# First stage of a gated two-layer kernel: first norm folded into the scores, second norm on ScalarE, a new order of the pieces

### What is the reference?

```python
def _L0_xattn_ref(b, h, W_b):
    hW = jnp.einsum('bqd,de->bqe', h, W_b[0])
    scores = jnp.einsum('bqe,bke->bqk', hW, b)
    attn = jax.nn.softmax(scores, axis=-1)
    return jnp.einsum('bqk,bkd->bqd', attn, b)
...
# x: (4, 512, 128), ctx_1024: (4, 77, 128)
x = x + jnp.tanh(g_xattn[0]) * _L0_xattn_ref(ctx_1024, _layernorm(x), L0_xattn_W_b)
# quantised to 8 bits by the largest |layernorm(x)| of the whole tensor:
x = x + jnp.tanh(g_ffn[0]) * _L0_ffn_ref(_layernorm(x), ...)
x = x + jnp.tanh(g_xattn[1]) * _L1_xattn_ref(_layernorm(x), ctx_1024, ctx_1024, mask, ...)
x = x + jnp.tanh(g_ffn[1]) * _L1_ffn_ref(_layernorm(x), ...)   # 8 experts, top 2
```

### What was edited?

The first norm is no longer applied to x. Each row of `wbT` has its mean subtracted (`centre`), so that a constant added to a row of x drops out of the scores, and x is transposed as it is loaded. The scores are then short of the factor 1/sigma, which `exp` takes as its per-row scale, and the negated row maximum is multiplied by it. `exp` also writes the row sums through its accumulator. The second norm is one ScalarE activation for each tile, x times 1/sigma plus a shift of minus mean times 1/sigma; GpSimd works out the shift for blocks 0 to 2, DVE for block 3. A table load (set 18) is written by hand behind the last exp. The order of the pieces is new on all engines. Lines that only rename semaphores, move the zeroing and the gates into functions, or shift an index are left out.

```diff
                 ins.then_inc(rstd_ready, 1)
                 pool.wait_ge(rstd_ready, turn_)
-            for n in rsqrt_turns[0:NB - 1]:
-                rsqrt(n)
+            def second_shift(b):
+                link(pool.tensor_scalar(rtp[:], mv[:, NB + b, :, 0], -1.0, None, ALU.mult))
+                pool.tensor_tensor(shift[:, b, :], rtp[:], rstd[:, NB + b, :], ALU.mult).then_inc(shift_ready, 1)
+                pool.wait_ge(shift_ready, b + 1)
+            for b in range(NB - 1):
+                rsqrt(NB + b)
+                second_shift(b)
             pool.wait_ge(gu_psum, 1)
...
             def A1(b):
                 act.wait_ge(nmA_ready, b + 1)
                 for j in range(TB):
-                    ins = act.activation(pA[:, b, j, :], sbank(b)[:, j * KS:(j + 1) * KS], ACT.Exp, bias=nmA[:, b, j:j + 1])
+                    ins = act.activation(pA[:, b, j, :], sbank(b)[:, j * KS:(j + 1) * KS], ACT.Exp, bias=nmA[:, b, j:j + 1],
+                                         scale=rstd[:, b, j:j + 1], accum_out=sumA[:, b, j:j + 1])
                 ins.then_inc(pA_ready, 1)
             def A2(b):
...
                     act.wait_ge(oA_psum, b - 1)
                 act.activation(pTA[:, b % 2, :], bank[2][0:KS, :], ACT.Copy).then_inc(pTA_ready, 1)
-            def weights_B():
+            def A4(b):
+                if b < NB - 1:
+                    act.wait_ge(shift_ready, b + 1)
+                else:
+                    act.wait_ge(last_shift, 1)
+                if b >= 2:
+                    act.wait_ge(hT_psum, NB + b - 1)
+                    act.wait_ge(amx_done, b - 1)
+                for j in range(TB):
+                    ins = act.activation(h[:, b % 2, j, :], xs[:, b * TB + j, :], ACT.Identity, bias=shift[:, b, j:j + 1],
+                                         scale=rstd[:, NB + b, j:j + 1])
+                ins.then_inc(h_ready, 1)
+            def A5(b):
+                copy_hT(NB + b, h2T[:, b, :])
+            def weights_B1():
                 act.wait_ge(wq8_ready, 1)
                 act.activation(wqb[:], wq8[:], ACT.Copy)
                 act.activation(wdb[:], wd8[:], ACT.Copy).then_inc(wq_ready, 1)
+            def weights_B2():
                 act.wait_ge(wT_psum, 1)
                 act.wait_ge(wdrow_psum, 1)
                 act.activation(wguT[:].rearrange("p c f -> p (c f)"), wide[:, 1, :].bitcast(BF16)[:, 0:2 * NF * P], ACT.Copy)
...
                 act.wait_ge(kv_psum, 2)
                 act.activation(va[:], wide[0:KS, 3, :].rearrange("p (b d) -> p b d", b=NB), ACT.Copy).then_inc(va_ready, 1)
+            zeros()
             A0(0)
+            copy_mA()
             A0(1)
+            gates()
+            A0(2)
             A1(0)
-            A0(2)
             A2(0)
             A1(1)
             A0(3)
             A2(1)
             A1(2)
+            A2(2)
             A1(3)
-            weights_B()
-            A2(2)
-            copy_hT(NB, h2T[:, 0, :])
+            act.add_instruction(mybir.InstLoadActFuncSet(name=nc.get_next_instruction_name(), act_func_set_id=18, ins=[], outs=[],
+                                                         engine=mybir.EngineType.Activation))
+            A4(0)
             A2(3)
-            copy_hT(NB + 1, h2T[:, 1, :])
+            weights_B1()
+            A4(1)
+            A5(0)
+            weights_B2()
+            A5(1)
+            A4(2)
+            A4(3)
+            A5(2)
+            A5(3)
             weights_C()
-            for b in range(2, NB):
-                copy_hT(NB + b, h2T[:, b, :])
             for b in range(NB):
                 act.wait_ge(h8_ready, b + 1)
...
         @block.tensor
         def _(pe):
             def transpose_h(n, src):
-                pe.wait_ge(h_ready, n + 1)
+                if n < NB:
+                    pe.wait_ge(ld_x[n], 16)
+                else:
+                    pe.wait_ge(h_ready, n - NB + 1)
                 if n >= 1:
                     pe.wait_ge(hT_ready, n)
                 for j in range(TB):
...
                 for i in range(count):
                     pe.matmul(wide[:, 0, 0:P], identb[:], identb[:])
-            keep_warm(36)
-            pe.wait_ge(ld_ctx, 32)
-            pe.matmul(wide[:, 1, 0:NB * KS], wbT_s[:], ctxT_s[:]).then_inc(mA_psum, 1)
-            keep_warm(36)
-            def A0(n):
+            keep_warm(44)
+            def keys_A():
+                pe.wait_ge(wb_centred, 1)
+                pe.matmul(wide[:, 1, 0:NB * KS], wbT_s[:], ctxT_s[:]).then_inc(mA_psum, 1)
+            def A0(b):
                 keep_warm(WARM)
-                transpose_h(n, h[:, n % 2])
+                transpose_h(b, xb(b))
+            def A4(b):
+                keep_warm(WARM)
+                transpose_h(NB + b, h[:, b % 2])
             def A1(b):
                 keep_warm(WARM)
...
                 ins.then_inc(kv_psum, 1)
             A0(0)
+            keys_A()
             A0(1)
             A1(0)
+            A0(2)
             A1(1)
-            A0(2)
+            A0(3)
             A2(0)
             A1(2)
             A3(0)
-            A0(3)
+            A1(3)
             A2(1)
-            A1(3)
             A3(1)
-            weights_B()
             A2(2)
             A3(2)
-            A0(NB)
             A2(3)
+            A4(0)
             A3(3)
-            A0(NB + 1)
+            weights_B()
+            A4(1)
             weights_C()
-            A0(NB + 2)
-            A0(NB + 3)
+            A4(2)
+            A4(3)
             def column_max(k):
...
             def bn_sum(n, j):
                 return dve.bn_aggr(mv[:, n, j, :], st[:, n % NB, j, :])
-            def stats(n, over=None):
+            def stats(n):
                 for j in range(TB):
                     ins = bn_stat(n, j)
...
                     ins = bn_sum(n, j)
                 if own_rsqrt(n):
                     link(ins)
-                    rsqrt(mv[:, n, :, 1], rstd[:, n, :], rv[:, 0], rt[:, 0], over)
+                    rsqrt(mv[:, n, :, 1], rstd[:, n, :], rv[:, 0], rt[:, 0])
                 else:
                     ins.then_inc(stats_ready, 1)
-            def pair_stats(n):
+            def first_stats():
                 for k in range(2):
                     for j in range(TB):
-                        if n == 0 and j == 0:
+                        if j == 0:
                             dve.wait_ge(ld_x[k], 16)
-                        ins = bn_stat(n + k, j)
+                        ins = bn_stat(k, j)
                 link(ins)
+                pair_sums(0)
             def pair_sums(n):
                 for k in range(2):
...
                 for j in range(TB):
                     ins = normal(n, j, dst)
                 ins.then_inc(h_ready, 1)
-                dve.wait_ge(h_ready, n + 1)
+                dve.wait_ge(h_ready, n - NB + 1)
+            def centre():
+                dve.wait_ge(ld_ctx, 32)
+                link(dve.bn_stats(stw[:], wbT_s[:]))
+                link(dve.bn_aggr(mvw[:], stw[:]))
+                dve.tensor_scalar(wbT_s[:], wbT_s[:], mvw[:, 0:1], None, ALU.subtract).then_inc(wb_centred, 1)
             def A1(b):
                 dve.wait_ge(sA_psum, b + 1)
-                dve.tensor_reduce(nmA[:, b, :], sbank(b)[:, 0:TB * KS].rearrange("p (j k) -> p j k", k=KS), AX.X, ALU.max,
-                                  negate=True).then_inc(nmA_ready, 1)
+                link(dve.tensor_reduce(nmA[:, b, :], sbank(b)[:, 0:TB * KS].rearrange("p (j k) -> p j k", k=KS), AX.X, ALU.max,
+                                       negate=True))
+                dve.tensor_tensor(nmA[:, b, :], nmA[:, b, :], rstd[:, b, :], ALU.mult).then_inc(nmA_ready, 1)
             def A2(b):
                 dve.wait_ge(pA_ready, b + 1)
-                link(dve.tensor_reduce(sumA[:, b, :], pA[:, b], AX.X, ALU.add))
                 link(dve.reciprocal(rA[:, b, :], sumA[:, b, :]))
                 if b == 0:
                     dve.wait_ge(gates_ready, 1)
                 link(dve.tensor_scalar(rA[:, b, :], rA[:, b, :], th[:, 0:1], None, ALU.mult))
-            def A3(b, over=None):
+            def A3(b):
                 dve.wait_ge(oA_psum, b + 1)
                 for j in range(TB):
                     t = b * TB + j
...
                                                    in1=xs[:, t, :], op0=ALU.mult, op1=ALU.add)
                 ins.then_inc(xA_ready, 1)
                 dve.wait_ge(xA_ready, b + 1)
-                stats(NB + b, over)
+            def shift_of_last():
+                b = NB - 1
+                dve.scalar_tensor_tensor(out=shift[:, b, :], in0=mv[:, NB + b, :, 0], scalar=-1.0, in1=rstd[:, NB + b, :],
+                                         op0=ALU.mult, op1=ALU.mult).then_inc(last_shift, 1)
             def A4(b):
-                if b != NB - 2:
-                    normalise(NB + b, h[:, b % 2])
```

(74 more changed lines are left out.)

### What did one profiled run look like?

One profiled execution on the slowest core, in us unless ns is written; L12 is line 12 of the kernel. 1 busy time (PEld: TensorE's weight loads), 2 busy tenths in 40 slices (PEclk: granted clock), 3 DMA queues, 4 the chain that ended last, 5 costly groups with the idle time before them and its releaser, 6 DMA issues.

```text
span 364.8 us, 6350 instructions
## 1 busy us (share of the span) xinstructions
PE 266.3 (73%) x2078; PEld 188.2 (52%) x2091; DVE 213.8 (59%) x727; ACT 126.0 (35%) x286; POOL 114.0 (31%) x248
## 2 busy tenths in 40 slices
PE   7695834627766988986976879376967879899920
PEld 7584721106332233434433435376857869899910
DVE  4796875878863240562467268878394635444415
ACT  4163137425122225124331453322323334444400
POOL 4015307403730000020003715236607773434420
PEclk9896755555998899996999899658898999999975
DMA  7100002998510000000000101581661297874028
GB/s 202 52 2 0 1 4 66 344 353 292 127 37 0 0 2 0 2 0 2 0 2 0 52 16 34 191 274 39 221 203 55 70 345 252 257 210 122 31 73 272
DMA packets 31342, 38.34 MB, mean 105 GB/s; under 512 B 8606, under 2 KB 22421, under 8 KB 31311
## 3 DMA queue, kind: packets, MB, share of 16 engines
q1 hardware_dynamic: 24000, 22.02, 20.4%
q0 software_dynamic: 4160, 13.98, 10.9%
q10 hardware_dynamic: 3151, 1.96, 1.7%
HBM read 22.76 MB, written 15.47 MB: 105 GB/s over the span
## 4 chain that ended last, share of the span: by engine, by line
PE 45%; DVE 28%; ACT 7%; issue 6%; POOL 5%; DMA 5%; SPq 2%; POOLq 0%; DVEq 0%; ACTq 0%
PE wide L1009 13%; PE bank L1018 3%; DVE mC L1274 2%; PE duo L1018 2%; DVE st L1066 2%; PE wide L882 2%; DMA xs<-in_x 2%; ACT space L570 2%; DMA space<-expert_out 2%; PE duo L994 2%; DVE space L1255 2%; PE bank L903 2%; PE duo L886 2%; PE wide L886 1%; PE bank L906 1%
## 5 line engine op out<-in xcount | busy, mean ns | idle before, releaser
L1009 PE MATMUL wide<-space,w1r 128*128 128x128 f32 x468 | 63.9, 291 | 0.0
L1009 PEld LDWEIGHTS wide<-space,w1r 128*128 128x128 f32 x468 | 60.3, 206 | 0.1
L441 POOL DMA_INDIRECT expert_out<-space x39 | 38.3, 981 | 39.4 <-ACT space L648 35.4
L382 POOL TENSOR_SCALAR rvp<-mv 128x4 f32<-128x4 f32 x10 | 2.8, 277 | 140.6 <-DVE mv L1069 140.2
L1453 DVE SCALAR_TENSOR_TENSOR space<-space,wide 128x384 f32<-128x384 f32 x39 | 21.6, 553 | 42.3 <-ACT space L641 42.2
L430 POOL DMA_INDIRECT expert_rows<-pay,slot x32 | 30.9, 967 | 31.4 <-DVE slot L1385 21.9
L1274 DVE TENSOR_REDUCE mC<-wide 128x8 f32<-128x616 f32 x22 | 16.9, 792 | 22.3 <-PE duo L862 14.7
L570 ACT ACTIVATE space<-wide 103x512 f32<-103x512 f32 (+1 forms) x32 | 17.1, 601 | 33.1 <-PE wide L886 20.8
L1018 PE MATMUL bank<-w_s,space 128*128 x120 | 18.0, 288 | 8.1 <-DVE space L1457 8.1
L641 ACT ACTIVATE space<-wide 128x384 f32<-128x384 f32 x39 | 19.1, 490 | 12.5 <-PE wide L1009 10.3
L1457 DVE TENSOR_TENSOR space<-space,wide 128x384 f32<-128x384 f32 x39 | 21.6, 553 | 1.7 <-PE wide L1009 0.3
(11 more groups left out here) (248 smaller groups left out, 555.2 us busy)
## 6 DMA issues: line engine op xcount, KB each, us to landing
w1r<-in_w1T SPq DMA_DIRECT2D x39, 352.0 KB, 4.1
expert_rows<-blank POOLq DMA_DIRECT2D x2, 3240.0 KB, 17.1
expert_rows<-blank POOLq DMA_DIRECT2D x1, 2808.0 KB, 27.7
space<-expert_rows SPq DMA_DIRECT2D x39, 72.0 KB, 3.7
xs<-in_x SPq DMA_DIRECT2D x4, 256.0 KB, 4.5
w_s<-in_w2T SPq DMA_DIRECT2D x2, 512.0 KB, 5.2
space<-expert_out SPq DMA_DIRECT2D x4, 256.0 KB, 5.5
space<-expert_out ACTq DMA_DIRECT2D x4, 256.0 KB, 4.7
```

What stands on the lines that cost most here:

```text
L441: pool.indirect_dma_start(planes, bass.IndirectOffsetOnAxis(ap=mpay[:, i % XRING, D:D + 1].bitcast(I32), axis=0), my[:, i % XRING, :], Non ...
L1009: ins = pe.matmul(wide[:, 2 * (i % 2) + g, c * P:(c + 1) * P], w1r[:, i % RING, g * F + F0[c]:g * F + F0[c] + P], mhT[:, i % 2, :])
```

### How long did it take before?

| | |
|---|---|
| median of 3 runs | 366.33 us (365.07 to 367.72) |
| the profiled execution | 366.55 us, span 364.8 us |
| PE busy | 266.3 us (73%) |
| DVE busy | 213.8 us (59%) |
| ACT busy | 126.0 us (35%) |
| POOL busy | 114.0 us (31%) |
| chain that ended last | PE 45%, DVE 28%, ACT 7%, issue 6%, POOL 5%, DMA 5% |
| mean granted TensorE clock | 0.845 |

### What happened to the run time?

New time over old: 0.9647, so faster.

| | before | after |
|---|---|---|
| median of 10 runs | 366.99 us (364.05 to 373.57) | 353.63 us (350.70 to 355.53) |
| ratio, 95% interval | | 0.9647 (0.9600 to 0.9695) |
| profiled execution, span | 366.55, 364.8 us | 357.70, 355.9 us |
| DVE busy | 213.8 us | 205.3 us |
| ACT busy | 126.0 us | 134.0 us |

The kernel is 3.5% faster, 13.4 us by the medians. The profiled execution was slower than any of the ten timed ones; a second trace of the same kernel (352.84 us, span 351.1) is used wherever the end of the kernel is spoken of.

What follows compares the result with a forecast made beforehand. Up to about 54 us the kernel was taken as one chain through VectorE. Four terms, 6 + 4 + 1.3 + 1.5 = 12.8 us, gave a forecast of 353.5 us, range 348.5 to 359.5.

Steps and rivals of the forecast that it cites:

- Earlier scores: First stage: transposes start when x lands, first row maximum waits only for 1/sigma, starting near 11 us, not 17.20; 6 us.
- Less work on VectorE: Behind the first maximum: VectorE loses three blocks of second norm and the exponentials' sums, 5.1 us; 4 counted as gain.
- Table load: Ahead of the first Silu: load issued by hand earlier, where ScalarE waits anyway, if that set serves Silu too; 1.3 us.
- Weights' transposes behind the blocks on TensorE: First stage, TensorE: weight preparation no longer stands ahead of the blocks; 1.5 us of VectorE's waits near 37 us back.
- The fourth term: TensorE's order in the first stage: weight preparation no longer ahead of the blocks, counted at 1.5 us.
- the rest of the kernel move forward as a whole: Behind the first stage: everything hangs on semaphores, nothing has a start of its own, so all of it moves forward.
- The way to the other side: Second norm's handovers cost 3 us per block and the lower clock spreads: about 370 us; slower by over 1% 0.02.

### Why was the prediction right, and which term was mis-sized?

**The outcome and its cause.** The changed kernel takes 353.63 us where the kernel before took 366.99; 353.5 with a range of 348.5 to 359.5 was forecast. The gain lies in the first stage, which ends 12.7 to 12.9 us earlier (51.23 to 38.34 and 38.54 us in two traces). No one part makes up the gain. Three parts of similar size do, each measured by undoing it alone in the changed kernel (353.58 us when measured again): with the first norm back ahead of the transposes the kernel took 359.45 us, 5.9 more; with the weights' transposes back ahead of block 2 on TensorE and ScalarE 358.41 us, 4.8 more; with the second norm back on VectorE 358.18 us, 4.6 more. A fourth, the table load, is worth 1.3 us by the trace (354.93 us without it). By the ratios to the kernel before, the three are 5.8, 4.9 and 3.8 us, with an interval of some 2 us to either side on each. The stage shows their overlap better: with one of them undone it ends 5.7 to 5.9, 5.3 to 5.5 and 4.2 to 4.4 us later, 15.2 to 15.8 in sum, where all the changes together gained 12.7 to 12.9. So they overlap by 2.5 to 3 us. The new order on VectorE was not undone by itself, and what it is worth stays open.

**Earlier scores, forecast 6 us: right.** The claim was that x would be transposed as it lands, that the first row maximum would wait only for 1/sigma, and that it would start near 11 us instead of 17.20. It starts at 10.45 and 11.06 us in two traces. With the norm put back it starts at 16.74, and the rest of the stage, from that maximum to the meeting of the absolute maxima, takes 27.5 us, against 27.5 and 27.9 in the two traces of the changed kernel. The stage is shifted and keeps its length.

**Less work on VectorE (second norm and sums of the exponentials moved), forecast 4 of 5.1 us: right, its make-up only in part.** Moving the second norm alone is worth 3.8 to 4.6 us. The forecast priced 12 of its tiles at 343 ns, 4.1 us; tiles in a row overlap, and three blocks at 1.12 us are 3.4. ScalarE is slower at a tile (481 ns against 343), but it works beside VectorE. The sums of the exponentials, which the forecast counted in full, can't be told from nothing by the times: 354.24 us with them back on VectorE. In that kernel's trace the stage ends 1.0 to 1.2 us later, but at a lower granted clock on the way. Moving the sums frees 1.8 us on VectorE and puts 16 reads of 0.2 us on ScalarE, which the forecast had left out, as it had the dearer exp. The Trainium skill, "ScalarE: Activation LUTs", section "What ACT_TABLE_LOAD costs", says that a scale or bias read from a `[128,1]` operand adds about 93 ns to an activation. The trace agrees: with one such operand more the exp went from 324 to 412 ns, 88 ns more, and it is the operand that costs it (411 ns with the scale and no accumulator, 325 with the accumulator and no scale).

**Table load, forecast 1.3 us: right.** The set loaded by hand serves Silu too: no other load stands ahead of it. Left to come by itself, the load takes 1.28 us directly ahead of the first Silu (43.36 us, Silu at 44.65), and at its new place, 23.82 us, it delays nothing that counts: the absolute maxima meet at 38.34 us with it and at 38.38 without. The Trainium skill, "ScalarE: Activation LUTs", section "What ACT_TABLE_LOAD costs", puts a switch to another set at about 2.66 us, 1.28 of load and about 1.38 of drain. Here the load is 1.28 us as stated, but the Silu begins 1.29 us after the load does, so only the load was paid, and the measurement decides.

**Weights' transposes behind the blocks on TensorE, forecast 1.5 us: the wrong size.** This is the step that failed, by a factor of three: 4.8 us. The forecast looked at VectorE's waits near 37 us, in the trace one of 4.57 us, and counted 1.5 of it. It should have asked what stood ahead of that wait. In the kernel before, TensorE's order put the transposes of the feed-forward's weights ahead of block 2's attention. These weights wait for a quantisation that VectorE does late, so TensorE did nothing from 27.0 to 31.5 us, and from 31.5 to 38 us it ran the weights' transposes and block 2's pieces at a granted clock of 0.50 (1.2 GHz) while VectorE was busy 1.89 of 6.5 us. From block 1's statistics to block 2's that made 11.0 us, now 4.0. With only this order put back, TensorE is idle for 6.34 us, the granted clock is 0.67 and 0.56 in the windows of 22 to 27 and 27 to 31 us where the changed kernel has 1.00, and block 2's statistics come 10.1 us behind block 1's. The two windows that the forecast quoted showed it, VectorE busy 8.39 of 9 us in 22 to 31 us and the granted clock of 0.50 in 31 to 40; they were read as one chain through VectorE.

**Why the sum came out all the same.** Two errors cancel, and that is luck. The fourth term was 3.3 us too small; against that, the parts overlap by 2.5 to 3 us, where the forecast added them up in full. The forecast also had the rest of the kernel move forward as a whole. That holds for the work but not for every execution: in a second trace of the changed kernel the lead is 14.7 us at the first Silu, 13.1 at the copy of combT near 103 us and 13.7 in the span; in the first trace it is only 10.7 at that copy. The stretch between the two points took 58.00 us before, at a mean granted clock of 0.71; 59.56 us at 0.67 and 62.25 us at 0.64 in these two traces; and 57.76 us at 0.71 in a trace of the changed kernel without the hand-written table load. So the change doesn't always cost time there. That the clock makes the difference is a reading of traces, not the outcome of an experiment.

**The way to the other side**, by which every block's second norm would pay 3 us in the handover from VectorE over GpSimd to ScalarE, didn't come about. ScalarE waited 1.8 us in all for the shifts, and GpSimd, with two square-root chains in a row from 24.5 to 34.0 us, is on the chain that ended last for that stretch but wasn't long enough to eat the gain. It is now a limit of that stretch.

### What carries over to other kernels?

When several engines run fixed orders, look for an independent piece of work that stands ahead of the critical one and waits for something late: here it cost its own wait and then a stretch at the lower clock, and it showed as one jump in the distance between like pieces of successive blocks (11.0 us where its neighbours are 4.0 and 5.2), not in the totals. A per-row step such as a norm ahead of a product can be taken off the front, as here, by letting the statistics catch up later, as exp's scale; if the pieces behind keep their distances, the whole stage shifts. Undo the parts one at a time: parts that are each worth 5 us may still overlap, and a sum that comes out right is no proof of its terms.

### What did the runs show of the hardware beyond what was expected?

- An activation with an accumulator output is followed by a read of its own, 0.2 us each (16 of them, 3.2 us on ScalarE for four blocks); a per-row scale added 88 ns to an exp of 77 columns (324 to 412 ns), the accumulator output none (325 ns).
- The lower clock outlasted the wait that it came with: in the kernel before, TensorE idle from 27.0 to 31.5 us, then a granted clock of 0.50 through 6.5 us in which it was busy 6.40. With the weights' transposes put back in the changed kernel it came again: idle for 6.34 us, then 0.56 in 27 to 31 us. In the kernel before, the four transposes of block 2's exponentials took 1.08 us at the lower clock, those of block 0 0.61 us at full clock.
